# The keys of a unit in three transfers for all heads, in place of three per head, in three attentions on eight cores

## The chip, the cores and the metric

One Trainium2 chip, 8 cores, one launch. Cores 0 to 3 work on one batch element, 4 to 7 on the other, each on 256 of its 1024 rows; no core waits for another. The metric is the device time of the slowest core in microseconds (us). A core has TensorE (PE; its loading of weights is PEld in the profile), VectorE (DVE), ScalarE (ACT), GpSimd (POOL) and SyncE (SP), which here only issues transfers; 16 DMA engines carry them out. Each engine runs its own instructions in order.

## What is computed

A perceiver layer (cross-attention of `x` to a context, a residual, a feed-forward with GELU) and then a decoder layer (masked self-attention, cross-attention to the same context, a feed-forward with ReLU, three layer norms). Width 512, 16 heads of 32. Cut to the attentions:

```
q = (x @ Wq + bq).reshape(b, t, 16, 32);  k, v likewise from inp        # inp: 2048 context rows
attn = softmax(einsum('bthd,bshd->bhts', q, k) / sqrt(32))
x = x + einsum('bhts,bshd->bthd', attn, v).reshape(b, t, 512) @ Wo + bo
...
x = layernorm(x + mha(x, x, x, mask))            # masked self-attention
x = layernorm(x + mha(x, context, context))      # cross-attention
```

Everything is float32 in and out.

## The kernel before, in words

A core projects the context to the keys and values of both cross-attentions, leaves them in DRAM, and then runs three attentions, each followed by its dense part: **attn0** (384 query rows, 2048 keys), **attn1** (256 query rows, 512 keys; a longer branch for other masks is not taken here) and **attn2**, the last attention (256 query rows, 2048 keys). All three are one function, `attention`.

Products of float32 values are made with numbers split into a high and a low part, `k_hi` and `k_lo`. For a score, the 32 dimensions of a head stand three times on the partitions: partitions 0 to 31 of `k_st` hold `k_hi`, 32 to 63 `k_lo`, 64 to 95 `k_hi` again (and three more rows, of -1, from a memset). So each head's keys need three transfers, to 32 partitions each: 256 KB a transfer with 2048 keys, 64 KB with 512.

Heads are worked in **units** of `G` heads: G = 2 in attn0 (8 units), G = 4 in attn1 and attn2 (4 units). The tiles `k_st` and `q_st` have `SLOTS = 3` slots, so unit u and unit u + 3 share one. SP issues, for a unit, `load(u)` (queries L673, keys L678) and `load_values(u)` (L682). Units 0, 1 and 2 are issued at the start, with the bias and the output weights (L687, L689) between units 0 and 1. After that, unit u + 3 is issued when `v_done` tells that unit u's last values have been weighed; all DMAs of SP go through one queue in the order of their issue.

On TensorE a unit has two passes. The **first pass** (`first_pass`, L748) makes tiles of scores of 128 queries by 1024 keys, NS of them per unit (12 in attn0, 4 in attn1, 16 in attn2, head after head), of which VectorE takes the maximum (L942, masked L937). The maxima are turned (L756) and become the three extra rows of `q_st` by a copy of ScalarE (L884). The **second pass** (L779) makes the scores again, transposed and less the maximum, in steps k of 128 keys; ScalarE takes the exponential (L879), GpSimd adds pairs of steps (L731), and TensorE weighs the values and sums up (L790, L794).

The order on TensorE is a plan made ahead (`plan`, `uses`): the first pass of unit 0 goes first; then, within the steps k of unit u's second pass, the tiles of unit u + 1 are interleaved, ahead of need by up to five tiles (`LEAD`). So the first tile of unit u + 2 stands past the middle of unit u + 1's second pass, and the first tile of unit 1 right behind the first step of unit 0's second pass.

Ahead of the first tile of a unit TensorE waits for the unit's queries (`q_loaded`); ahead of the first tile of each head it waits for that head's three transfers (`k_loaded[slot][g]`, 48 = 3 x 16).

Of the kernel before, what the change touches and what calls it, by code (L numbers as in the profile page):

```python
# [15 lines left out]
F32 = mybir.dt.float32  # L16
# [8 lines left out]
P = 128  # L25
# [3 lines left out]
HD = D // HEADS  # L29
# [45 lines left out]
def row_bias(vector, parts=P):  # L75

    return vector.rearrange("(o f) -> o f", o=1).broadcast_to([parts, vector.shape[0]])
# [427 lines left out]
def attention(nc, const, tag, k_parts, q_parts, values, queries, wo, bias, y, masked=False, ahead=None, probs=8, values_slots=2, feed=None):  # L505
# [14 lines left out]
    k_hi, k_lo = k_parts  # L520
    q_hi, q_lo = q_parts
    G = 4 if queries <= 256 else 2
# [8 lines left out]
    SLOTS = 3  # L531
# [55 lines left out]
    with ExitStack() as stack:  # L587
        core = Core(nc, stack, tag)
# [5 lines left out]
        k_st = core.sbuf("k_st", [P, SLOTS, G, S], F32R)  # L594
# [24 lines left out]
        ps_o = core.psum("ps_o", [P, CH])  # L619
        ps_d = core.psum("ps_d", [P, CH])  # L620
        q_loaded = [core.sem(f"q_loaded{s}") for s in range(SLOTS)]
        k_loaded = [[core.sem(f"k_loaded{s}_{g}") for g in range(G)] for s in range(SLOTS)]
        v_loaded = [core.sem(f"v_loaded{s}") for s in range(V_SLOTS)]
        minus_ones = core.sem("minus_ones")
        s_ready = core.sem("s_ready")
# [41 lines left out]
        @block.sync  # L667
        def _(sp):
            def load(u):
                slot = u % SLOTS  # L670
                rows = slice(u * G * HD, (u + 1) * G * HD)
                for part, at in ((q_hi, 0), (q_hi, 1), (q_lo, 2)):
                    sp.dma_start(q_st[at * HD:(at + 1) * HD, slot, :].bitcast(F32).rearrange("d (g q) -> d g q", g=G),  # L673
                                 part[rows, :].rearrange("(g d) q -> d g q", d=HD)).then_inc(q_loaded[slot], 16)
                for g in range(G):
                    head = slice((u * G + g) * HD, (u * G + g + 1) * HD)
                    for part, at in ((k_hi, 0), (k_lo, 1), (k_hi, 2)):
                        sp.dma_start(k_st[at * HD:(at + 1) * HD, slot, g].bitcast(F32), part[head, :]).then_inc(k_loaded[slot][g], 16)  # L678

            def load_values(u):  # L680
                slot = u % V_SLOTS
                sp.dma_start(v_sb[:, slot].rearrange("p g k d -> p g (k d)"),  # L682
                             values[u * G:(u + 1) * G].rearrange("g p f -> p g f")).then_inc(v_loaded[slot], 16)

            load(0)
            load_values(0)
            sp.dma_start(b_row, row_bias(bias)).then_inc(b_loaded, 16)  # L687
            for (weights, _, _), stage, there in zip(to_split, w_stage, w_loaded):
                sp.dma_start(stage, weights.rearrange("(k p) n -> p k n", p=P)).then_inc(there, 16)  # L689
            for u in range(1, SLOTS):  # L690
                load(u)
                if u < V_SLOTS:
                    load_values(u)
            for u in range(UNITS - V_SLOTS):
                sp.wait_ge(v_done, (u + 1) * PAIRS)
                load_values(u + V_SLOTS)
                if u + SLOTS < UNITS:
                    load(u + SLOTS)
            if feed:
                for n in range(len(feed.slots)):  # L700
                    feed.load(sp, n)
# [36 lines left out]
        def _(pe):  # L738
            def first_pass(at, u, n):
                slot, qb, half = u % SLOTS, n // HALVES * TILE_BLOCKS, n % HALVES  # L740
                if n == 0:
                    pe.wait_ge(q_loaded[slot], (u // SLOTS + 1) * 48)
                g = qb * P // queries
                if half == 0 and qb * P % queries == 0:
                    pe.wait_ge(k_loaded[slot][g], (u // SLOTS + 1) * 48)
                for j in range(2):
                    block, keys = (qb, half * 1024 + j * CH) if TILE_BLOCKS == 1 else (qb + j, 0)
                    mm = nc.tensor.matmul(ps_s[:, at, j, :], q_st[0:3 * HD, slot, block * P:(block + 1) * P],  # L748
                                          k_st[0:3 * HD, slot, g, keys:keys + CH], start=True, stop=True)
                mm.then_inc(s_ready, 1)  # L750
# [9 lines left out]
            def use(i):  # L760

                if i >= 2:
                    before = uses[i - 2][0]
                    pe.wait_ge(s_done if before == "tile" else row_done, uses_up_to[i - 2][before])
                if uses[i][0] == "turn":
                    turn_maxima(i % 2, uses[i][1])
                else:
                    first_pass(i % 2, *uses[i][1:])
# [87 lines left out]
            for k in range(KT):  # L856
                if k < KT - 1:
                    pe.wait_ge(o_done, k + 1)
                for r in range(tiles):
                    if k == KT - 1:  # L860
                        pe.wait_ge(last_done, r + 1)
                    rows = slice(r * P, (r + 1) * P)
# [481 lines left out]
def build_program(nc, ins, out):  # L1344
# [16 lines left out]
    with ExitStack() as stack:  # L1361
# [42 lines left out]
        def cross_attend(n, q_parts):  # L1404

            tiles = len(PARTS[n])
            with joined(f"0_{n}", p["W1"], p["W2"], early=0 if tiles * P <= OWN else FeedWeights.STAGES):
                attention(nc, const, f"attn0_{n}", k0, q_parts, v0, tiles * P, p["Wo"], p["bo"], rows[n][:],
                          **({"probs": 4, "values_slots": 1} if tiles * P <= OWN else {}), feed=const["feed"])
                close_and_feed(nc, const, f"ff0_{n}", None, rows[n][:], tiles, p["b1"], p["b2"], ACT.Gelu_apprx_tanh)  # L1410

        def self_attend(chunks):

            tag, S = f"_{chunks}", chunks * CH
            project(nc, const, f"self{tag}", [row_tiles[c * CH // P:(c + 1) * CH // P] for c in range(chunks)], CH, [
                Matrix("T", t["sa_qw"], t["sa_qb"], OWN, q1, live=const["live"][:]), Matrix("T", t["sa_kw"], t["sa_kb"], S, k1),
                Matrix("V", t["sa_vw"], t["sa_vb"], S, (v1,))])
            with ExitStack() as shared:
                wq_hi, wq_lo = (shared.enter_context(nc.sbuf_tensor(f"wq{part}{tag}", [P, KT, D], F32R)) for part in ("hi", "lo"))
                with joined(f"1{tag}"):  # L1420
                    attention(nc, const, f"attn1{tag}", [k[:, 0:S] for k in k1], q1, v1[:, :, 0:S // P * HD], OWN, t["sa_ow"], t["sa_ob"],
                              own, masked=True, ahead=(t["ca_qw"], wq_hi, wq_lo))
                    close_attention(nc, const, f"close{tag}", own, OWN_TILES, (t["g1"], t["be1"]))
                project(nc, const, f"query2{tag}", [row_tiles[:OWN_TILES]], OWN, [
                    Matrix("T", None, t["ca_qb"], OWN, q2, split=(wq_hi, wq_lo))])
# [14 lines left out]
        with joined("2", t["w1"], t["w2"], early=2):  # L1440
            attention(nc, const, "attn2", k2, q2, v2, OWN, t["ca_ow"], t["ca_ob"], own, probs=4, feed=const["feed"])
            close_and_feed(nc, const, "ff1", (t["g2"], t["be2"]), own, OWN_TILES, t["b1"], t["b2"],
                           ACT.Relu, (t["g3"], t["be3"]), out, out_stored)
# [33 lines left out]
```

## Time and profile before

| | |
|---|---|
| runs | 1015.96, 933.49, 939.77 us, median 939.77 |
| profiled execution | 935.75 us, span of its slowest core (core 5) 934.0 us, other cores 916.8 to 933.7 |
| TensorE | busy 789.7 us, 85% of the span |
| VectorE, ScalarE, GpSimd | 45%, 40%, 41% |
| DMA | 117.8 MB, mean 126 GB/s |
| transfers of keys to `k_st` | 144 |

In a timeline row stand the start and the length in us, the engine, the line, the operation, what it writes and reads, how many were merged, and in brackets the idle time of the engine ahead of it with what ended it. "DMA to landing" is the time from the start of an issue on SP to the arrival of its last byte. The granted clock (PEclk) is TensorE's: 1.00 is 2.4 GHz, 0.50 is 1.2 GHz. The attentions lie at about 213 to 450 us (attn0), 589 to 670 us (attn1) and 692 to 856 us (attn2).

### The profile page before, as it was taken

To read this page: it belongs to the slowest core of one execution; us is meant where nothing else is said; L and a number is where in the kernel's file an instruction comes from. 1 tells how busy PE (TensorE), PEld (TensorE's weight loads), DVE (VectorE), ACT (ScalarE), POOL (GpSimd) and SP (SyncE) were. 2 spreads that over 40 slices of the span, in tenths; PEclk is the share of its full clock that TensorE was granted. 3 is DMA by queue.
4 is the path that set the end of the run, shared out by engine and by line. 5 is a ranking of instruction groups with operands and counts; after the bars stand their busy time and mean duration, and the time that the engine had idled before them with its cause. 6 is when DMAs were issued, how large, how long until landed. Compare 5 with 4: busy or idle time off the path is not lost. (4 is left out here: it accounts for less than half of the span.)

```text
span 934.0 us, 11989 instructions; the slowest of 8 cores (916.8 to 934.0 us)
## 1 busy us (share of the span) xinstructions
PE 789.7 (85%) x4631; PEld 533.5 (57%) x4631; DVE 423.6 (45%) x641; ACT 371.8 (40%) x692; POOL 380.6 (41%) x209
## 2 busy tenths in 40 slices
PE   4999999994899999998799868277638899995696
PEld 3877888872444444443589766145433666653585
DVE  1233333233766868670432112244418667603454
ACT  3321212220366566667355141053310566663461
POOL 3600000205355666567233144354336567773331
PEclk9999999995599999999899959577965799998698
DMA  7796865548623344430351053752049936201830
GB/s 198 208 268 207 233 181 143 148 143 212 146 53 87 69 103 104 103 113 1 67 150 66 1 151 137 188 135 71 24 117 259 236 90 145 91 2 25 235 112 23
DMA packets 84016, 117.81 MB, mean 126 GB/s; under 512 B 13552, under 2 KB 50416, under 8 KB 80880
## 3 DMA queue, kind: packets, MB, share of 16 engines
q1 hardware_dynamic: 83952, 116.97, 47.5%
q8 instruction: 39, 0.64, 0.3%
q14 instruction: 25, 0.20, 0.1%
HBM read 84.44 MB, written 32.51 MB: 125 GB/s over the span
## 5 line engine op out<-in xcount | busy, mean ns | idle before, releaser
L731 POOL TENSOR_TENSOR attn_pair<-attn_prob 128x768 f32<-128x768 f32 (+1 forms) x101 | 205.0, 2030 | 131.3 <-ACT attn_prob L879 131.2
L879 ACT ACTIVATE attn_prob<-attn_ps_t 128x384 f32<-128x384 f32 (+1 forms) x416 | 199.1, 530 | 133.5 <-PE attn_ps_t L779 112.6
L942 DVE TENSOR_REDUCE attn_mx<-sums 128x1 f32<-128x1024 f32 x160 | 192.0, 1220 | 104.2 <-PE sums L748 103.7
L748 PE MATMUL sums<-attn_k_st,attn_q_st 96*128 96x512 f32 x352 | 138.9, 496 | 55.1 <-DMA attn_k_st<-k_hi 49.3
L779 PE MATMUL attn_ps_t<-attn_q_st,attn_k_st 99*128 99x256 f32 (+1 forms) x576 | 152.8, 359 | 14.0 <-ACT attn_q_st L884 6.8
L779 PEld LDWEIGHTS attn_ps_t<-attn_q_st,attn_k_st 99*128 99x128 f32 x576 | 96.6, 198 | 102.6 <-ACT attn_prob L879 76.4
L748 PEld LDWEIGHTS sums<-attn_k_st,attn_q_st 96*128 96x128 f32 x352 | 69.4, 228 | 101.5 <-issue 48.4
L494 POOL TENSOR_TENSOR ctx_w_lo<-ctx_w_stage,ctx_w_hi 128x512 fp32r<-128x512 f32 x20 | 26.1, 1334 | 145.0 <-ACT ctx_w_hi L414 135.1
L717 POOL MEMSET attn_k_st<- 3x4096 f32 (+2 forms) x9 | 36.7, 4075 | 88.2 <-POOLq L56 87.8
L446 ACT ACTIVATE ctx_t_hi<-ctx_ps_y,ctx_b_col 128x512 fp32r<-128x512 f32 (+1 forms) x36 | 24.2, 678 | 117.4 <-PE ctx_ps_y L402 86.7
L402 PE MATMUL ctx_ps_y<-ctx_xT_hi,ctx_w_hi 128*128 128x512 f32 (+1 forms) x144 | 57.4, 398 | 12.3 <-POOL ctx_w_lo L494 12.2
L474 DVE SCALAR_TENSOR_TENSOR ctx_t_lo<-ctx_ps_y,ctx_b_col,ctx_t_hi 128x512 fp32r<-128x512 f32 (+1 forms) x36 | 26.3, 736 | 88.5 <-ACT ctx_t_hi L446 88.5
L1332 POOL TENSOR_TENSOR ff_w_lo<-feed,ff_w_hi 128x1024 fp32r<-128x1024 f32 x12 | 30.3, 2526 | 77.6 <-ACT ff_w_hi L1275 77.6
L1314 DVE TENSOR_TENSOR ff_h_lo<-ff_h,ff_h_hi 128x384 fp32r<-128x384 f32 (+1 forms) x32 | 25.3, 792 | 70.9 <-ACT ff_h L1290 70.9
L402 PE MATMUL ctx_ps_y<-ctx_xT_lo,ctx_w_hi 128*128 128x512 f32 (+1 forms) x144 | 56.9, 395 | 0.0
L402 PE MATMUL ctx_ps_y<-ctx_xT_hi,ctx_w_lo 128*128 128x512 f32 (+1 forms) x144 | 56.6, 393 | 0.0
L794 PE MATMUL attn_ps_o<-attn_prob,attn_v_sb 128*32 128x384 f32 x512 | 56.3, 503 | 0.0
L402 PE MATMUL ctx_ps_y<-ctx_w_hi,ctx_xT_hi 128*128 128x512 f32 x128 | 51.4, 402 | 1.9 <-DVE ctx_t_lo L474 1.9
L402 PE MATMUL ctx_ps_y<-ctx_w_hi,ctx_xT_lo 128*128 128x512 f32 x128 | 51.4, 402 | 0.0
L402 PE MATMUL ctx_ps_y<-ctx_w_lo,ctx_xT_hi 128*128 128x512 f32 x128 | 51.4, 401 | 0.0
L884 ACT ACTIVATE attn_q_st<-sums 3x768 fp32r<-3x768 f32 (+1 forms) x16 | 14.5, 906 | 75.1 <-PE sums L756 74.3
L1246 PE MATMUL ff_ps_h<-ff_xT_hi,ff_w_hi 128*128 128x384 f32 (+1 forms) x128 | 42.1, 329 | 2.1 <-DVE ff_xT_lo L1309 2.1
(179 smaller groups left out, 1245.7 us busy)
## 6 DMA issues: line engine op xcount, KB each, us to landing
attn_k_st<-k_hi SPq DMA_DIRECT2D x64, 256.0 KB, 9.8
k_hi<-ctx_t_hi SPq DMA_DIRECT2D x32, 256.0 KB, 4.8
k_lo<-ctx_t_lo SPq DMA_DIRECT2D x32, 256.0 KB, 6.1
v<-ctx_v_out SPq DMA_DIRECT2D x8, 1024.0 KB, 6.2
attn_k_st<-k_lo SPq DMA_DIRECT2D x32, 256.0 KB, 9.0
feed<-in_L_xattn_W SPq DMA_DIRECT2D x16, 512.0 KB, 4.5
attn_v_sb<-v SPq DMA_DIRECT2D x8, 512.0 KB, 5.5
attn_v_sb<-v SPq DMA_DIRECT2D x4, 1024.0 KB, 10.6
```

The source lines that it names most:

```text
L402: mm = nc.tensor.matmul(to, stationary, moving, start=(k == 0 and i == 0), stop=(k == KT - 1 and i == 2))
L474: nc.vector.scalar_tensor_tensor(out=t_lo[:, g, 0:W], in0=ps_y[:, g, 0:W], scalar=b_col[:, m, g:g + 1], in1=t_hi[:, g, 0:W].bitcast(F32), ...
L494: nc.gpsimd.tensor_tensor(w_lo[:, k], w_stage[:, i % 2, k], w_hi[:, k].bitcast(F32), ALU.subtract).then_inc(w_done, 1)
L717: nc.gpsimd.memset(k_st[3 * HD:ROWS, slot].bitcast(F32), -1.0).then_inc(minus_ones, 1)
L731: nc.gpsimd.tensor_tensor(pair[:, (u * PAIRS + p) % PAIR_SLOTS, :], prob[:, slot_of(u, 2 * p), :], prob[:, slot_of(u, 2 * p + 1), :], ALU. ...
L748: mm = nc.tensor.matmul(ps_s[:, at, j, :], q_st[0:3 * HD, slot, block * P:(block + 1) * P], k_st[0:3 * HD, slot, g, keys:keys + CH], start ...
L779: mm = nc.tensor.matmul(to, k_st[0:ROWS, slot, g, k * P:(k + 1) * P], q_st[0:ROWS, slot, g * queries:(g + 1) * queries], start=True, stop= ...
L794: mm = nc.tensor.matmul(out[(2 * i + g) * HD:(2 * i + g + 1) * HD, 0:queries], lefts[g], right[:, g * queries:(g + 1) * queries], start=fi ...
L879: nc.scalar.activation(prob[:, slot_of(u, k), j * BANK:(j + 1) * BANK], ps_t[:, j, 0:BANK], ACT.Exp, scale=SCALE).then_inc(exp_done, 1)
L942: nc.vector.reduce_max(mx[:, u % 2, n:n + 1], tile, AX.X).then_inc(s_done, 1)
L1246: mm = nc.tensor.matmul(ps_h[:, t % 2, 0:W], stationary, moving, start=(k == 0 and j == 0), stop=(k == KT - 1 and j == 2))
L1332: nc.gpsimd.tensor_tensor(lo, feed.place(2 * i + 1), hi.bitcast(F32), ALU.subtract).then_inc(w2_done, 1)
```

## The change

From unit 1 on, `load(u)` issues one transfer of all G heads for each of the three parts, 32 partitions x G x keys; the queries ahead of it stay as they are. Unit 0 keeps its transfers and waits per head, under semaphores of its own. TensorE then waits once per unit for keys, ahead of the unit's first tile and for all heads, in place of once per head.

```diff
-        k_loaded = [[core.sem(f"k_loaded{s}_{g}") for g in range(G)] for s in range(SLOTS)]
+        k_loaded = [core.sem(f"k_loaded{s}") for s in range(SLOTS)]
+        first_loaded = [core.sem(f"first_loaded{g}") for g in range(G)]
...
+                if u > 0:
+                    for part, at in ((k_hi, 0), (k_lo, 1), (k_hi, 2)):
+                        sp.dma_start(k_st[at * HD:(at + 1) * HD, slot].bitcast(F32), part[rows, :].rearrange("(g d) s -> d g s", d=HD)).then_inc(
+                            k_loaded[slot], 16)
+                    return
                 for g in range(G):
                     head = slice((u * G + g) * HD, (u * G + g + 1) * HD)
                     for part, at in ((k_hi, 0), (k_lo, 1), (k_hi, 2)):
-                        sp.dma_start(k_st[at * HD:(at + 1) * HD, slot, g].bitcast(F32), part[head, :]).then_inc(k_loaded[slot][g], 16)
+                        sp.dma_start(k_st[at * HD:(at + 1) * HD, slot, g].bitcast(F32), part[head, :]).then_inc(first_loaded[g], 16)
...
                 g = qb * P // queries
-                if half == 0 and qb * P % queries == 0:
-                    pe.wait_ge(k_loaded[slot][g], (u // SLOTS + 1) * 48)
+                if u == 0 and half == 0 and qb * P % queries == 0:
+                    pe.wait_ge(first_loaded[g], 48)
+                elif u > 0 and n == 0:
+                    pe.wait_ge(k_loaded[slot], (u // SLOTS + (slot > 0)) * 48)
```

What SP issues for unit 1 of the last attention, before (`attn_k_st` is the tile of keys, each row one issue or two alike):

```order
L673 DMA attn_q_st<-q_hi 32x4x256 x2
L673 DMA attn_q_st<-q_lo 32x4x256
L678 DMA attn_k_st<-k_hi 32x2048
L678 DMA attn_k_st<-k_lo 32x2048
L678 DMA attn_k_st<-k_hi 32x2048 x2
L678 DMA attn_k_st<-k_lo 32x2048
L678 DMA attn_k_st<-k_hi 32x2048 x2
L678 DMA attn_k_st<-k_lo 32x2048
L678 DMA attn_k_st<-k_hi 32x2048 x2
L678 DMA attn_k_st<-k_lo 32x2048
L678 DMA attn_k_st<-k_hi 32x2048
```

The same place on SP now, with the next unit's values or queries behind it:

```order
L674 DMA attn_q_st<-q_hi 32x4x256 x2
L674 DMA attn_q_st<-q_lo 32x4x256
L678 DMA attn_k_st<-k_hi 32x4x2048
L678 DMA attn_k_st<-k_lo 32x4x2048
L678 DMA attn_k_st<-k_hi 32x4x2048
L688 DMA attn_v_sb<-v 128x4x512
```

Twelve issues, head after head, have become three, part after part; the queries stay ahead of them and the values behind.

On TensorE, before, the first tile of unit 3 of the last attention and, one head on, the tile of head 1. Names of semaphores in brackets are those of their first owners in the program: `b_loaded2` and `b_loaded3` are here the keys of heads 0 and 1 in slot 0, `w_loaded4` the queries, `w_split` the maxima taken:

```order
L790 MATMUL attn_ps_o<-attn_prob,attn_v_sb 32x256 x7
L748 MATMUL sums<-attn_k_st,attn_q_st 128x512 [waits ctx0_b_loaded2,ctx0_w_loaded4,ctx0_w_split]
L748 MATMUL sums<-attn_k_st,attn_q_st 128x512
L779 MATMUL attn_ps_t<-attn_q_st,attn_k_st 128x256 [waits ctx0_t_hi_done]
...
L790 MATMUL attn_ps_o<-attn_prob,attn_v_sb 32x256 x7
L748 MATMUL sums<-attn_k_st,attn_q_st 128x512 [waits ctx0_b_loaded3,ctx0_w_split]
L748 MATMUL sums<-attn_k_st,attn_q_st 128x512
```

And now (`b_loaded2` is the one semaphore for all keys of slot 0, `first_loaded3` the maxima taken):

```order
L798 MATMUL attn_ps_o<-attn_prob,attn_v_sb 32x256 x7
L756 MATMUL sums<-attn_k_st,attn_q_st 128x512 [waits ctx0_b_loaded2,ctx0_w_loaded4,ctx0_first_loaded3]
L756 MATMUL sums<-attn_k_st,attn_q_st 128x512
L787 MATMUL attn_ps_t<-attn_q_st,attn_k_st 128x256 [waits ctx0_w_done]
...
L798 MATMUL attn_ps_o<-attn_prob,attn_v_sb 32x256 x7
L756 MATMUL sums<-attn_k_st,attn_q_st 128x512 [waits ctx0_first_loaded3]
L756 MATMUL sums<-attn_k_st,attn_q_st 128x512
```

No matmul has moved: the tile of head 1 has lost its wait for keys, and the first tile's wait now stands for the keys of four heads.

## Rows read from the trace of the kernel before

**Rows 1.** Windows: busy us (instructions) of each engine, PEclk, DMA share, GB/s.
```profile
274.00:299.00 25.00, 24.89 (x159) 11.42 (x158) 16.11 (x20) 15.61 (x36) 14.60 (x8) 1.00 0.42 97
764.00:794.00 30.00, 30.00 (x300) 19.48 (x296) 22.55 (x25) 18.80 (x34) 20.74 (x12) 1.00 0.65 154
721.00:734.00 13.00, 8.30 (x29) 5.98 (x29) 6.78 (x12) 6.39 (x7) 6.58 (x2) 0.50 1.01 231
716.00:721.50 5.50, 4.70 (x8) 2.01 (x8) 5.13 (x6) 0.00 (x0) 1.20 (x1) 0.50 1.01 223
405.00:412.00 7.00, 7.00 (x47) 3.18 (x47) 5.79 (x6) 4.41 (x11) 3.80 (x3) 1.00 0.92 329
```

**Rows 2.** Waits: total us, times, longest; the whole span, then 274 to 299.
```profile
PE sums L748 <- DMA attn_k_st<-k_hi: 49.3, 8, 14.0
...
PEld attn_ps_t L779 <- ACT attn_prob L879: 6.8, 15, 0.6
```

**Rows 3.** Line 678, attn2 unit 1: the last issue of keys (ns; start) and landing.
```profile
L678 SPq DMA_DIRECT2D attn_k_st<-k_hi x1: 625/625/625, 717.6 to 717.6; - x1
...
DMA to landing us min/median/max: 17.3/17.3/17.3
```

**Rows 4.** Timeline of PE, attn2, from the first tile of unit 1.
```profile
726.47 1.91 PE L748 MATMUL sums<-attn_k_st,attn_q_st 96*128 96x512 f32 x4
729.23 1.29 PE L779 MATMUL attn_ps_t<-attn_q_st,attn_k_st 99*128 99x256 f32 x4 [0.85 <-ACT attn_prob L879]
...
732.68 1.22 PE L748 MATMUL sums<-attn_k_st,attn_q_st 96*128 96x512 f32 x2 [0.46 <-DVE attn_mx L942]
```

**Rows 5.** Timeline of ACT at the same place.
```profile
727.28 1.28 ACT L879 ACT_TABLE_LOAD   x1
```

**Rows 6.** Attn2 unit 3: timeline of PE, first tile; line 678, last issue and landing.
```profile
781.97 0.73 PE L748 MATMUL sums<-attn_k_st,attn_q_st 96*128 96x512 f32 x2
...
L678 SPq DMA_DIRECT2D attn_k_st<-k_hi x1: 418/418/418, 773.1 to 773.1; - x1
...
DMA to landing us min/median/max: 14.1/14.1/14.1
```

**Rows 7.** The same for attn1, unit 1, then unit 3.
```profile
612.57 2.05 PE L748 MATMUL sums<-attn_k_st,attn_q_st 96*128 96x512 f32 x4 [1.83 <-DMA attn_k_st<-k_hi]
...
L678 SPq DMA_DIRECT2D attn_k_st<-k_hi x1: 419/419/419, 608.2 to 608.2; - x1
...
DMA to landing us min/median/max: 6.7/6.7/6.7
...
635.81 0.76 PE L748 MATMUL sums<-attn_k_st,attn_q_st 96*128 96x512 f32 x1 [6.03 <-DMA attn_k_st<-k_hi]
...
L678 SPq DMA_DIRECT2D attn_k_st<-k_hi x1: 419/419/419, 635.8 to 635.8; - x1
...
DMA to landing us min/median/max: 1.9/1.9/1.9
```

**Rows 8.** The same for attn0, unit 3, then unit 7.
```profile
286.55 0.63 PE L748 MATMUL sums<-attn_k_st,attn_q_st 96*128 96x512 f32 x2
...
L678 SPq DMA_DIRECT2D attn_k_st<-k_hi x1: 736/736/736, 277.9 to 277.9; - x1
...
DMA to landing us min/median/max: 9.3/9.3/9.3
...
389.54 0.63 PE L748 MATMUL sums<-attn_k_st,attn_q_st 96*128 96x512 f32 x2
...
L678 SPq DMA_DIRECT2D attn_k_st<-k_hi x1: 426/426/426, 380.9 to 380.9; - x1
...
DMA to landing us min/median/max: 9.6/9.6/9.6
```

**Rows 9.** Windows behind the pause of attn1's unit 3, columns as above.
```profile
637.50:642.00 4.50, 4.50 (x31) 3.19 (x34) 3.41 (x17) 1.70 (x3) 0.00 (x0) 0.53 0.00 0
642.00:648.00 6.00, 6.00 (x68) 3.54 (x58) 3.76 (x11) 3.07 (x6) 3.45 (x3) 1.00 0.01 3
```

## The prediction

> **What bounds the kernel now.** I read the stages first, then the waits, then the timeline of TensorE around the first tile of each unit. A middle unit of the first attention keeps TensorE busy 24.89 of 25 us and a middle unit of the last one 30.00 of 30, while no other engine passes 23 us in either [rows 1]. So inside the attentions TensorE's program, run in order, sets the pace, and what makes it stand still moves everything behind it. One such wait is already there: 49.3 us in 8 waits of the first pass's matmuls for keys, the longest 14.0 us [rows 2]. The change touches just that wait. So the question is when the last key of a unit lands, against the moment at which TensorE reaches the unit's first tile.
>
> **What the change removes.** For each unit from the second on, three issues on SP stand for 6 (two heads) or 12 (four heads). Over attn0 (7 units of 2 heads), attn1 and attn2 (3 units of 4 heads each) that is 21 + 27 + 27 = 75 issues fewer. At about 0.42 us each where the queue takes them at once (their durations stand with the landings below), SP saves some 31 us. No engine waits for SP's issuing, though, unless small transfers land as fast as they are issued (attn1's last unit, below). Where the bytes set the landing I cost the saving at nothing: between 721 and 734 us the DMA engines are busy throughout and move 231 GB/s [rows 1], and the last issue of that unit lands 17.3 us after it was made [rows 3]. The bytes are the same after the change. The bound from the other side: 9 issues x 0.42 = 3.8 us of an earlier landing; I take 0 and keep the gain for a rival.
>
> **What it adds.** Before, the first tile of a unit needed head 0 alone; now it needs all heads. I go by place, with the last landing of before as the landing of after, plus 0.3 us: the rate with a full queue is 223 GB/s in another stretch [rows 1], and 3.15 MB, four heads' keys, take 14.1 us at 223 and 13.6 at 231, so 0.5 us is the bound. From a landing to the matmul I allow 0.1 us. The wait stands on TensorE ahead of the next step of the second pass, so ScalarE's exps, GpSimd's pair sums and VectorE's maxima all stop behind it.
>
> *Last attention, unit 1.* TensorE reaches the first tile at 726.47 us and does not wait for keys there [rows 4]. The last head's last transfer is issued at 717.6 and lands 17.3 us later, at 734.9 [rows 3]. The new wait is 734.9 + 0.1 - 726.5 = 8.5 us, 8.8 with the slower landing. Some of it is won back: behind the first two tiles TensorE waited 0.85 us for ScalarE, which had its table loaded only at 728.56 [rows 4, 5], and later 0.46 us for VectorE [rows 4]; after a pause of 8 us neither is late. Net 8.8 - 1.3 = 7.5 us. Bounds: 5.5, if twice as much and more is won back, and 9, if nothing is.
>
> *Last attention, unit 2.* Its keys are issued without a wait and land on the old schedule, while TensorE comes some 7 us later: nothing.
>
> *Last attention, unit 3.* Its load is released by the end of unit 0, so it moves along with the delay. Its first tile ran at 781.97, its last landing is 773.1 + 14.1 = 787.2 [rows 6]: 5.3 us, 5.6 with the slower landing. TensorE has next to no slack here (30.00 of 30), so I take off only 0.4: 5.2. Then the clock. In attn1 a pause of 6.03 us ends at 635.81 [rows 7]; behind it the granted clock is 0.53 between 637.5 and 642.0, the lower level of 1.2 GHz, and 1.00 from then on [rows 9]. The new pause is nearly as long and comes at the full clock. Six microseconds at the lower level do little more than half their work, so a fall costs up to 3 us; I take 2, with 0 as the bound. Together 7.2 us, bounds 4.5 and 9.
>
> *Attn1.* Unit 1: TensorE had waited 1.83 us for head 0 and went on at 612.57; the last landing is 608.2 + 6.7 = 614.9 [rows 7], so 2.4 us more. Unit 2 then comes later than its old landing: nothing. Unit 3: head 0 released TensorE at 635.81, the last transfer landed at 635.8 + 1.9 = 637.7 [rows 7]. Landing 1.9 us after the issue, these transfers of 64 KB come as fast as they are issued; with three issues in place of twelve the queue's rate decides, and the keys come up to 1 us sooner. I take 636.8, so 1.0 us more. Sum 3.4, bounds 1.5 and 5 (no earlier landing).
>
> *Attn0.* Units 1 and 2 are loaded at the start, long enough ahead. The loads of units 3 to 7 are released by the end of the unit three before, all alike: unit 3 has its first tile at 286.55 and its last landing at 277.9 + 9.3 = 287.2, unit 7 at 389.54 and 380.9 + 9.6 = 390.5 [rows 8]. So about 0.8 us at five places, 1.1 with allowance and slower landing: 5.5 us. In such a unit TensorE waits 15 times for ScalarE, 6.8 us in all [rows 2], 0.45 us each; behind a pause the next of these is gone. I win back 0.55 at each place: 2.8 us net, bounds 0.5 and 6.
>
> **Sum.** 7.5 + 7.2 + 3.4 + 2.8 = 20.9 us. The profiled execution took 935.75 us, 1.75 more than its span of 934.0; the median of the runs shown, 939.77, lies 4.0 us above it. 935.75 + 20.9 is **957 us**. All lower bounds give 12 us, all upper ones 29; as they will not all fall to one side, the forecast's own range is 949 to 964.
>
> One rule speaks against the change. The rows first: with the keys under way, 32 partitions a transfer, the queue moves 231 GB/s; with feed weights over 128 partitions it moves 329 [rows 1]. The Trainium skill, "SBUF — State Buffer", section "Door 1: The DMA port swizzle", says that partitions 0 to 31 and 32 to 63 reach the same 8 of 16 ports, about 218 GB/s, and partitions from 64 on the other 8. By it a longer run of bytes into one such group overlaps less with the next: an estimate from its figure is 14.4 us for 3.15 MB in place of 13.6, some 3 us over the whole kernel, and a sum of about 960. The rows lie 6% above its figure, which agrees with a limit of that kind without showing it.
>
> **Rivals.**
> *Larger transfers run faster* (0.12). If keys in pieces of 0.5 and 1 MB moved at the feed weights' 329 GB/s [rows 1], 3.15 MB would take 9.6 us, not 13.6. The last attention's unit 1 then lands at 731 (3 us net) and unit 3 at 783 (1 us, no fall of the clock), attn0's five land ahead of their tiles, attn1 keeps about 2: 6 us, 942 us, not slower by 2%. For it: fewer and larger pieces. Against: the DMA engines are already busy throughout at 231 GB/s, so it is not for want of issues. It decides from about 300 GB/s. The Trainium skill, "DMA: Bandwidth & Descriptors", section "Rules for kernel authors", is on its side: many small transfers are to be joined into one large one.
> *The pauses are mostly won back* (0.17). Every place falls to its lower bound, the clock stays up: 5.5 + 4.5 + 1.5 + 0.5 = 12 us, 948 us. For it: in attn0 TensorE waits 0.45 us at a time for ScalarE anyway [rows 2]. Against: TensorE's 30.00 of 30 in the last attention.
> *Keys land later, or the clock falls more often* (0.14). If the joined transfers land 2 us later in the last attention's two places and 0.7 in attn0's five, that is 7.5 us; one more fall of the clock like that of [rows 9] adds 3: 967 us. For it: 32 partitions a transfer at the lower of the two rates. Against: the bytes and their queue stay.
> *No loss at all* (0.02). Fewer issues bring keys sooner only in attn1's unit 3, by 1 us or so; if every pause vanished besides, the kernel would end near 935 us. For that the last key would have to land ahead of 726.5 us in the last attention, 8.4 us sooner than it does.
>
> **How the numbers follow.** The forecast holds 0.55. Its own range of 949 to 964, taken out to the second and third rival, is 946 to 968 and holds 8 in 10. Slower by over 2% (about what a measurement of this kernel can tell from no change) begins at 954.5 us, from the profiled time: three quarters of the forecast, 0.41, and the third rival's 0.14, together 0.55. Faster by over 2% has 0.02 at most, from the last rival. The remaining 0.43 is within 2%.
>
> **What would show it.** The first pass's waits for keys should grow from 49.3 us by about 20, with 8 to 9 us ahead of the last attention's unit 1 and 5 to 6 ahead of its unit 3, the granted clock at the lower level for a while behind the latter, and five waits of about 1 us in attn0. Issues of keys should fall from 144 to 69, and the last of a unit should land where the last of its heads did, within a microsecond. The prediction is wrong if keys land well sooner (the 329 GB/s were right), if the pauses are there but the attentions take no longer (won back), or if attn0's units grow by much over 1 us each (later landings, or a lower clock there).

## The result and the profile after

The changed kernel took 965.5 us (median of 966.58, 959.08, 964.5 and 1015.59), the kernel before, with one more run beside it, 941.9. Now and then a die runs a whole execution at a lower clock, as in the fourth of these and on cores 0 and 1 of the profiled e4 below; such runs are left out of the comparisons, and of e4 the mean span is taken over cores 4 to 7. The other three runs of each kernel average 963.4 and 939.1 us. The ratio is 1.026 with a 95% interval of 1.014 to 1.037: slower beyond noise, but whether by more than 2% is not settled. The profiled execution is the one of 966.58 us. Its slowest core is again core 5, with a span of 964.7 us against 934.0: 30.7 us more, where the forecast had 20.9.

The rows that answer to [rows 2] come from the waits over the whole span (total us, times, longest):

```profile
PE sums L756 <- DMA attn_k_st<-k_hi: 74.4, 13, 14.3
```

It was 49.3 us in 8 waits, so the waits for keys grew by 25.1 us, in five more places. The next rows are the timeline of PE in the changed kernel, at the first tile of a unit: last attention, unit 1 and unit 3 [rows 4, 6], attn1 units 1 and 3 [rows 7], attn0 unit 3 [rows 8]. In brackets stands the idle time before it:

```profile
746.47 2.05 PE L756 MATMUL sums<-attn_k_st,attn_q_st 96*128 96x512 f32 x4 [8.17 <-DMA attn_k_st<-k_hi]
...
810.00 1.19 PE L756 MATMUL sums<-attn_k_st,attn_q_st 96*128 96x512 f32 x2 [7.12 <-DMA attn_k_st<-k_hi]
...
621.74 1.62 PE L756 MATMUL sums<-attn_k_st,attn_q_st 96*128 96x512 f32 x3 [6.96 <-DMA attn_k_st<-k_hi]
...
649.52 1.19 PE L756 MATMUL sums<-attn_k_st,attn_q_st 96*128 96x512 f32 x2 [7.25 <-DMA attn_k_st<-k_hi]
...
286.69 0.70 PE L756 MATMUL sums<-attn_k_st,attn_q_st 96*128 96x512 f32 x2 [1.04 <-DMA attn_k_st<-k_hi]
```

Before, the first two and the last had no wait for keys at all, and the two of attn1 had 1.83 and 6.03. Line 678 in the last attention: unit 3's last joined issue (ns, start in us) and its landing, then the first and the last of unit 1's three, which both read `k_hi`:

```profile
L678 SPq DMA_DIRECT2D attn_k_st<-k_hi x1: 429/429/429, 789.4 to 789.4; - x1
...
DMA to landing us min/median/max: 20.5/20.5/20.5
...
L678 SPq DMA_DIRECT2D attn_k_st<-k_hi x2: 642/784/927, 721.0 to 723.0; - x2
...
DMA to landing us min/median/max: 15.3/19.3/23.4
```

The last key of unit 1 lands at 723.0 + 23.4 = 746.4, and TensorE goes on at 746.47. The forecast's picture holds: TensorE stands until the last head is there. The windows around unit 3 show what is left to explain and what follows the pause (busy us and instructions of each engine, PEclk, DMA share, GB/s):

```profile
788.00:810.00 22.00, 14.88 (x149) 9.51 (x145) 13.57 (x17) 8.73 (x17) 12.33 (x8) 0.89 0.89 193
798.00:806.00 8.00, 4.87 (x49) 2.96 (x47) 5.81 (x9) 3.26 (x6) 6.16 (x5) 0.94 1.00 204
805.00:815.30 10.30, 5.30 (x28) 3.54 (x28) 1.22 (x1) 1.63 (x4) 3.07 (x2) 0.50 0.17 35
815.30:830.00 14.70, 14.70 (x151) 9.58 (x150) 9.94 (x9) 9.54 (x18) 7.46 (x4) 1.00 0.28 93
```

From 798 to 806 the DMA engines are busy throughout and move keys at 204 GB/s. The same stretch of the same unit's keys in the kernel before, not shown above:

```profile
776.00:784.00 8.00, 8.00 (x88) 4.96 (x80) 6.88 (x10) 4.96 (x10) 5.75 (x4) 1.00 1.01 228
```

Full engines there too, but 228 GB/s. At these rates 3.15 MB take 13.8 us before and 15.4 after, so the lower rate alone would make the joined keys land 1.6 us later (an estimate from the two windows). Behind the pause the clock lies at 0.50 until 815.3, as was forecast; 5.30 us of TensorE's work run at half speed, which costs some 2.65 us.

**How places are compared.** The slowest core is another one from run to run, and its span differs by 10 us between runs of the same kernel; the mean span of the eight cores differs less (920 to 927 us for the kernel before). So I measure, on every core of a profiled execution, the time from the first tile of one unit to the first tile of the next, take off what the kernel before needs on the same core, and average over the eight cores. The table gives these differences in us; the last column is the mean span less that of the profiled kernel before (925.3). That is one execution: the runs of the kernel before beside the experiments average 923.1 (with e1 to e4), 925.0 (e5, e6, e7, e9), 923.3 (f1, f2, e10) and 924.2 (e11). So the last column is good to some 2 us, and the columns of places decide.

| | attn0 units 1 to 7 | attn1 units 1 to 3 | attn2 unit 1 | unit 2 | unit 3 | mean span |
|---|---|---|---|---|---|---|
| forecast | 2.8 | 3.4 | 7.5 | 0 | 5.2, then 2 by the clock | 20.9 |
| changed kernel, core 5 alone | 3.9 | 8.0 | 8.4 | 0.9 | 7.2 | 30.7 |
| changed kernel | 1.6 | 7.1 | 9.9 | -0.6 | 5.9 | 26.6 |
| e1_one_wait_small | 0.9 | 5.1 | 7.6 | -0.6 | 4.7 | 18.6 |
| e2_join_attn2 | 0.3 | -1.6 | 9.7 | -1.0 | 5.9 | 13.5 |
| e3_join_attn0 | 3.1 | -0.5 | 0.0 | 0.5 | 0.0 | 4.1 |
| e4_join_attn1 | -0.3 | 6.4 | 0.0 | 0.9 | 1.1 | 7.9 (cores 4 to 7) |
| e5_pairs | 0.0 | 3.1 | 1.9 | -0.8 | 0.1 | 5.2 |
| e6_last_unit_apart | 1.4 | 5.0 | 9.1 | -1.0 | 0.0 | 12.2 |
| e7_part_order | 2.5 | 6.2 | 9.2 | -1.1 | 5.9 | 22.7 |
| f1_small_by_part | 2.5 | 6.3 | 9.3 | -1.2 | 5.8 | 22.2 |
| f2_small_reordered | 0.4 | 5.8 | 7.7 | -1.1 | 4.4 | 20.3 |
| e9_early_release | 0.1 | -4.2 | 0.0 | 0.2 | 0.0 | -4.7 |
| e10_joined_early_release | -0.1 | 0.8 | 9.8 | -1.0 | 0.0 | 10.2 |
| e11_release_and_order | 0.0 | -5.8 | 0.0 | 0.1 | 0.0 | -8.5 |

What is left out (the start, the stretches between attentions, the end) differs by up to 3.6 us either way.

### The profile page after: what moved, and what is told of

Read it like the earlier page. It is cut to its first block and busy times, and to the rows that moved or that the text cites. A ratio compares the mean times of both kernels' runs of the same rounds, so it can differ in the third digit from the quotient of the medians.

```text
span 964.7 us, 11889 instructions; the slowest of 8 cores (940.8 to 964.7 us)
## 1 busy us (share of the span) xinstructions
PE 796.4 (83%) x4631; PEld 537.1 (56%) x4631; DVE 426.4 (44%) x641; ACT 371.5 (39%) x692; POOL 380.8 (39%) x209
## 5 line engine op out<-in xcount | busy, mean ns | idle before, releaser
L756 PE MATMUL sums<-attn_k_st,attn_q_st 96*128 96x512 f32 x352 | 142.2, 507 | 77.9 <-DMA attn_k_st<-k_hi 74.4
L787 PE MATMUL attn_ps_t<-attn_q_st,attn_k_st 99*128 99x256 f32 (+1 forms) x576 | 154.8, 364 | 11.2 <-ACT attn_prob L887 5.6
L787 PEld LDWEIGHTS attn_ps_t<-attn_q_st,attn_k_st 99*128 99x128 f32 x576 | 99.5, 203 | 98.6 <-ACT attn_prob L887 72.3
L1322 DVE TENSOR_TENSOR ff_h_lo<-ff_h,ff_h_hi 128x384 fp32r<-128x384 f32 (+1 forms) x32 | 25.3, 793 | 70.4 <-ACT ff_h L1298 70.4
L798 PE MATMUL attn_ps_o<-attn_prob,attn_v_sb 128*32 128x256 f32 x640 | 44.2, 393 | 0.0
## 6 DMA issues: line engine op xcount, KB each, us to landing
attn_k_st<-k_hi SPq DMA_DIRECT2D x14, 512.0 KB, 10.3
```

The source lines that it names most:

```text
L787: mm = nc.tensor.matmul(to, k_st[0:ROWS, slot, g, k * P:(k + 1) * P], q_st[0:ROWS, slot, g * queries:(g + 1) * queries], start=True, stop= ...
L798: mm = nc.tensor.matmul(out[g * HD:(g + 1) * HD, 0:queries], lefts[g], right[:, g * queries:(g + 1) * queries], start=first and i == 0, st ...
L1322: nc.vector.tensor_tensor(h_lo[:, t % HR, :], h[:, t % 2, :], h_hi[:, t % HR, :].bitcast(F32), ALU.subtract).then_inc(h_done, 1)
```

## The experiments

**Theory A:** the cost is the coarser wait alone. **Theory B:** the wait makes most of it, and the joined transfers land later besides. The first run separates the wait from the size of a transfer, the next three the places.

**e1_one_wait_small**, against the changed kernel:

```diff
-                    for part, at in ((k_hi, 0), (k_lo, 1), (k_hi, 2)):
-                        sp.dma_start(k_st[at * HD:(at + 1) * HD, slot]..., part[rows, :]...).then_inc(k_loaded[slot], 16)
+                    for g in range(G):
+                        for part, at in ((k_hi, 0), (k_lo, 1), (k_hi, 2)):
+                            sp.dma_start(k_st[at * HD:(at + 1) * HD, slot, g]..., part[head, :]).then_inc(k_loaded[slot], 16)
...
-                    pe.wait_ge(k_loaded[slot], (u // SLOTS + (slot > 0)) * 48)
+                    pe.wait_ge(k_loaded[slot], (u // SLOTS + (slot > 0)) * 48 * G)
```

> Keys come in three transfers per head again, as before, but TensorE waits once per unit for all heads of it, as after the change. Theory A (the cost is the coarser wait alone; the size of a transfer does not matter): the time of the changed kernel, ratio to before 1.025, waits of the first pass for keys about 74 us, and in the first masked attention unit 1 still lands 13 to 17 us after its first issue. Theory B (the wait makes most of it, and the large transfers land later besides): ratio 1.017 to 1.020, some 6 us less than the changed kernel, waits about 68 us; attn1 grows by 3 to 4 us over its units and not by 8, the last attention's unit 1 waits about 8 us and its unit 3 about 5, where the last key of unit 3 lands some 20.4 us after the first issue and not 21.5.

Measured: 956.1 and 959.0 us, against a mean of 933.8 for five runs of before on the same chip. By the slowest core this is 1.025, which is A's figure, not to be told from the changed kernel, and above what B expected. The mean spans are 943.9 and 945.4, that is 18.6 and 20.1 us over the profiled kernel before and 20.8 and 22.3 over the 923.1 of its own chip; the changed kernel's three runs lie 26.6, 22.4 and 25.3 over the profiled one. So whole spans tell the two apart only roughly, and the waits and places have to. Its waits and its first tiles of the last attention's units 1 and 3:

```profile
PE sums L757 <- DMA attn_k_st<-k_hi: 60.9, 8, 12.4
```

```profile
732.19 2.05 PE L757 MATMUL sums<-attn_k_st,attn_q_st 96*128 96x512 f32 x4 [7.04 <-DMA attn_k_st<-k_hi]
...
791.66 1.19 PE L757 MATMUL sums<-attn_k_st,attn_q_st 96*128 96x512 f32 x2 [4.28 <-DMA attn_k_st<-k_hi]
```

Waits of 7.0 and 4.3 us in place of 8.2 and 7.1, and 60.9 us in all, not A's 74 nor B's 68. So the coarser wait makes 0.9 + 5.1 + 7.6 + 4.7 = 18.3 us of the places' growth, and joining adds the rest. A alone falls; B's mechanism stands, though it missed the ratio and attn1's growth (5.1, expected 3 to 4).

**e2_join_attn2, e3_join_attn0, e4_join_attn1**: the changed kernel with `PIECE` heads in a transfer and a wait for each piece; 1 is as before, G as after the change.

```diff
+        PIECE = G if G == 4 and not masked else 1        # e2; e3: G if G == 2 else 1; e4: G if masked else 1
-                    for part, at in ((k_hi, 0), (k_lo, 1), (k_hi, 2)):
+                    for c in range(G // PIECE):
+                        for part, at in ((k_hi, 0), (k_lo, 1), (k_hi, 2)):
...
-                elif u > 0 and n == 0:
-                    pe.wait_ge(k_loaded[slot], ...)
+                elif u > 0 and half == 0 and qb * P % (PIECE * queries) == 0:
+                    pe.wait_ge(k_loaded[slot][g // PIECE], ...)
```

> Only the last attention takes its keys joined, with one wait; the first two have them per head as before. If the places add up: the last attention's growth in the changed kernel, 8.4 + 0.9 + 7.2 = 16.5 us, so a span about 16 us over before on core 5 (core 5 was 934.0, so about 950), with two waits of 8 to 9 and 6 to 7 us and a fall of the granted clock behind the second. If part of this growth was handed down from delays in the earlier attentions: under 12 us.

> Only the first attention takes its keys joined. If the places add up: about 4 us over before by its units on core 5, perhaps 3 more up to the next attention, so 4 to 7 us on the span. Waits of about 1 us ahead of units 3 to 7. If the joined transfers of two heads cost nothing beyond scatter: 0 to 2 us.

> Only the masked attention takes its keys joined. If the places add up: about 8 us over before on core 5 (3.4 at unit 1, 0.9 at unit 2, 3.7 at unit 3), of which 3.4 was the forecast. Theory B says that units 1 and 2 land some 3 us later than per head, with the stretch in which they load moving about 180 GB/s and not 250. If the 8 us were a delay handed down from attn0: 3 to 4 us here.

Measured: 951.7, 946.3 and 953.6 us. In the attention that each joins, the units grow by 14.6, 3.1 and 6.4 us, together 24.1, against 23.9 for all three at once: the places add up, and nothing is handed down from one attention to the next. The spans that were expected of core 5 did not come (932.7 in e2, below before's 934.0), as core 5 is not the slowest in every run. All three ran on one chip with e1, so joined and small stand side by side: last attention unit 1 9.7 against 7.6, unit 3 5.9 against 4.7, attn1 6.4 against 5.1, attn0 3.1 against 0.9. In attn1, unit 2's keys land 14.1 us behind their first issue in e4 and 10.3 in e1, later as B said; unit 1's only 0.5 us later (14.4 and 13.9). The shares are right to a microsecond or so: attn1 of e2, which is as before, reads -1.6.

The 3.1 of attn0 is mostly two cores: 0 and 5 grow by 9.1 and 8.7 us, the other six by 1.2 on average. In e3 core 5 waits for keys four times in attn0's units 3 to 7, 5.9 us in all and 2.3 at most, and its granted clock lies at 0.50 from 340.9 to 351.2 us. Falls of the clock from attn0's third unit on, 3.4 to 10.2 us long and each at a pause for keys of 1.3 to 2.3 us, came on three cores of e3, two each of the changed kernel, e7 and f1, and one of e1. None came where attn0 waits per head (before, e2, e4, e5, e9, e11), nor in e6, f2 and e10. So joining costs 4.6 us beyond the wait in attn1 and attn2, and in attn0 between 0.7 (the changed kernel's 1.6 against 0.9) and 2.2: 5 to 7 us in all.

**e5_pairs**: `PIECE = 2 if G == 4 else 1`.

> In the attentions of four heads the keys come joined by pairs of heads, six transfers of a unit in place of three or twelve, with a wait for each pair; the first attention has them per head. If the cost hangs on how much must land ahead of the first tile: in the last attention half of a unit's keys lands some 6.5 us ahead of the rest, so unit 1 waits 2 to 3 us (10 in the changed kernel, mean of the cores), unit 3 not at all, attn1 takes 2 to 3 us more over its units and not 7; the mean span of the cores 5 to 6 us over before, that is 0.5 to 0.6%, and the ratio within 1%. If each pause cost the same whatever its length (the clock, the engines started anew): some 15 us over before, 1.6%.

Measured: 942.8 and 934.2 us, beside a median of 938.1 for before. The mean span is 5.2 us over before in the profiled run, as expected, but 0.6 in the other, so by whole runs pairs are not told from before. By places: unit 1 of the last attention +1.9, unit 3 +0.1, attn1 +3.1. The cost hangs on how much must land ahead of the first tile, not on the pause as such. The first tile of unit 1:

```profile
734.59 1.62 PE L759 MATMUL sums<-attn_k_st,attn_q_st 96*128 96x512 f32 x3 [2.13 <-DMA attn_k_st<-k_hi]
```

**e6_last_unit_apart**: only the last attention's last unit is taken back.

```diff
-                if u > 0:
+                if u > 0 and not last_apart(u):        # last_apart: G == 4 and not masked and u == LAST
...
-                if u == 0 and half == 0 and qb * P % queries == 0:
-                    pe.wait_ge(first_loaded[g], 48)
+                if (u == 0 or last_apart(u)) and half == 0 and qb * P % queries == 0:
+                    pe.wait_ge(first_loaded[g], 48 if u == 0 else 96)
```

> The changed kernel, but the last unit of the last attention has its keys per head with a wait per head. If that unit's pause costs its wait and the fall of the clock behind it: no wait of 5 to 7 us there, no stretch at the lower clock between 800 and 820 us, and the mean span of the cores 7 to 9 us under the changed kernel's 950. If the fall of the clock comes anyway: 5 to 6 us under, with the lower clock still there.

Measured: 946.1 us, mean span 12.2 over before and 14.4 under the changed kernel, more than expected: 5.9 at the unit and 2.9 behind its first tile, as expected, but also 2.1 in attn1 and 3.5 in small shares elsewhere, where the two kernels are alike. The pause is gone, and so is the fall of the clock:

```profile
785.00:800.00 15.00, 15.00 (x153) 10.01 (x152) 11.10 (x14) 9.44 (x18) 11.01 (x8) 1.00 0.49 108
800.00:815.00 15.00, 15.00 (x146) 9.48 (x144) 11.46 (x11) 9.31 (x18) 9.74 (x5) 1.00 0.42 141
```

This holds on all eight cores: in the 10 us from unit 3's first tile the granted clock is 1.00 on every core here and in the kernel before, and 0.70 to 0.83 in the changed kernel, 0.76 on average. So 10 x 0.24 = 2.4 us is about the clock's share at this place, and the pause is its cause. In e1, where the pause is shorter, the mean is 0.73: the fall comes with the coarser wait, joined or not.

**e7_part_order**: why do joined transfers land later? The three in another order.

```diff
-                    for part, at in ((k_hi, 0), (k_lo, 1), (k_hi, 2)):
+                    for part, at in ((k_hi, 0), (k_hi, 2), (k_lo, 1)):
```

> The changed kernel with the three joined transfers of a unit in another order: partitions 0 to 31, then 64 to 95, then 32 to 63. If the joined transfers land later because neighbours in the queue write to the same half of the ports (partitions 0 to 31 and 32 to 63): the last key of a unit in the last attention lands 1 to 2 us sooner than in the changed kernel, and its units 1 and 3 grow over before by about 7.6 and 4.7 us (mean of the cores) in place of 9.9 and 5.9. If it is the size of a transfer, whatever its partitions: 9.9 and 5.9 again, within 0.7.

Measured: 957.9 us, units 1 and 3 at 9.2 and 5.9, a full stretch at 202 GB/s. In the last attention the order of joined transfers is worth nothing that shows. In attn0, where a joined transfer has 512 KB, the median packet of 8 KB falls from 621 ns (changed kernel) to 591, but attn0 does not grow less (2.5 against 1.6). And this did not settle the question: at 204 GB/s a transfer of 1 MB keeps the 16 DMA engines on one group of 32 partitions for 5 us, whatever comes next.

**f1_small_by_part and f2_small_reordered**, against e1, tell it apart: small transfers, but all of one group of partitions behind one another, or small ones with another neighbour.

```diff
-                    for g in range(G):
-                        for part, at in ((k_hi, 0), (k_lo, 1), (k_hi, 2)):
+                    for part, at in ((k_hi, 0), (k_lo, 1), (k_hi, 2)):                 # f1
+                        for g in range(G):
...
+                        for part, at in ((k_hi, 0), (k_hi, 2), (k_lo, 1)):             # f2
```

> Transfers per head and one wait for all heads, but in another order: all heads' keys for partitions 0 to 31 first, then all for 32 to 63, then all for 64 to 95. So the transfers are small and the queue still writes to one group of 32 partitions for a long time, as joined ones make it. If the group of partitions makes the joined transfers slow: a packet of 8 KB takes about 645 ns as with joined transfers (575 per head in the usual order), 9 us of full DMA engines bring 1.86 MB of keys and not 2.06, and the last attention's units 1 and 3 grow by 9.1 to 9.9 and 5.9 us (mean of the cores). If it is the size of a transfer: 575 ns, 2.06 MB, and 7.6 and 4.7 us.

> Transfers per head and one wait for all heads, each head's three in the order partitions 0 to 31, 64 to 95, 32 to 63. If it helps to have different groups under way at once, and neighbours in the queue decide which: packets of 8 KB at 575 ns or some 10 to 20 ns less, and the units' last landing up to 0.5 us sooner. If the order is nothing: as per head in the usual order, 575 ns, growth of 7.6 and 4.7 us in the last attention.

Measured: 959.8 and 957.8 us. Windows of 8 us in the middle of the last attention's unit 3's keys, first e1, then f1:

```profile
780.00:788.00 8.00, 7.38 (x72) 4.66 (x72) 6.94 (x8) 4.34 (x8) 5.36 (x3) 1.00 1.03 225
```

```profile
797.00:805.00 8.00, 6.07 (x66) 3.65 (x58) 6.87 (x10) 3.95 (x8) 5.72 (x4) 1.00 1.03 209
```

The same 12 transfers of 256 KB, the same full engines, and 209 GB/s in place of 225 only because the order changed. Over all eight cores the median packet of 8 KB of that unit's keys took 575 ns before, 586 in e1 and 575 in f2, but 642 in f1, 649 in the changed kernel, 644 in e7 and 629 with pairs. Units 1 and 3 of f1 grow by 9.3 and 5.8, like joined ones, and those of f2 by 7.7 and 4.4, like e1. So it is not the size of a transfer that makes joined keys late but the long block that goes to one group of 32 partitions: 24 packets on each of 16 engines times 74 ns (649 less 575) is 1.8 us for a unit's 3.15 MB. One thing is not separated: with the group of partitions the tensor that is read changes too (`k_hi`, `k_lo`, `k_hi`), so that it is the writing and not the reading is argued. The order of f2 is worth a little: unit 3's keys land 19.0 us behind their first issue against 19.4 in e1, and in attn0 the median packet takes 553 ns against 574.

**e9_early_release**: against the kernel *before*. With the places known, the release is the next question: the loads of unit u + 3 wait for the last values of unit u, though the second pass reads queries and keys last.

```diff
-                sp.wait_ge(v_done, (u + 1) * PAIRS)
-                load_values(u + V_SLOTS)
                 if u + SLOTS < UNITS:
+                    sp.wait_ge(t_ready, 2 * (u + 1) * KB)
                     load(u + SLOTS)
+                sp.wait_ge(v_done, (u + 1) * PAIRS)
+                load_values(u + V_SLOTS)
```

> The kernel before, but queries and keys of unit u + 3 are loaded when the second pass of unit u, their last reader, is done, and no longer wait for the last of its values. If the wait of 6.03 us ahead of attn1's unit 3 is set by this release: it falls by the time between the two, 1.5 to 3 us, and the mean span of the cores by as much, 0.2 to 0.3%. If the values of unit u + 2, which now come behind, are late: a new wait for values and no gain.

Measured: 927.2 us, ratio to before 0.988 (0.985 to 0.990), and a mean span 6.8 us under before. The distance to attn1's unit 3 falls by 5.6 us (mean of the cores), twice what I expected, since the issue comes 5.2 us earlier (14.4 us behind unit 1's first tile and not 19.6). No wait for values took its place. Its waits for keys:

```profile
PE sums L749 <- DMA attn_k_st<-k_hi: 42.8, 9, 13.1
```

**e10_joined_early_release**: the same edit on the changed kernel.

> The changed kernel with the earlier release of queries and keys (when the second pass of the unit three before is done). With this release the last keys of a unit landed 4 us ahead of its first tile in the first attention and 1.7 us ahead in the last one's unit 3, per head. So if the cost of joining is lateness against the tile and nothing else: no pause is left in units 3 to 7 of the first attention, none or under 1 us ahead of the last attention's unit 3 and no fall of the clock there, while unit 1 of the last and of the masked attention, which are loaded at the start, keep theirs (about 9.5 and 3.5 us): the mean span of the cores some 11 to 13 us under the changed kernel and 12 to 15 over before, ratio to before about 1.015. If joining costs at every unit whatever the margin: 5 us under the changed kernel, about 1.02.

Measured: 944.7 us, ratio to before 1.012 (1.008 to 1.016), some 10.5 us over before by the mean span of its four runs, less than the 12 to 15 expected. The pauses of attn0 are gone, as the last keys land 3 to 4 us ahead of the tile; in the last attention's unit 3 they land 0.9 us ahead, and there is no pause either, with the clock at 1.00 behind its first tile on all cores:

```profile
795.71 0.73 PE L757 MATMUL sums<-attn_k_st,attn_q_st 96*128 96x512 f32 x2
```

Unit 1 keeps its 9.8 us, as its keys are loaded at the start and no release can bring them forward. The same joined transfers cost nothing that shows where they land ahead of their tile, and the whole wait where they do not.

**e11_release_and_order**: e9 with the order of f2, in all three attentions and unit 0 too.

> The kernel before with the earlier release of queries and keys, and each head's three transfers in the order partitions 0 to 31, 64 to 95, 32 to 63. The release alone gave a ratio of 0.988 and a mean span of the cores 7 us under before. If a better mix of partition groups in the queue is worth something where TensorE still waits for keys (unit 0 of each attention, attn1's units): 0.5 to 1.5 us more, ratio 0.986 to 0.988. If those waits are set by something else (the bytes ahead in the queue, the release): the ratio of the release alone, 0.987 to 0.989.

Measured: 929.5 us over 12 runs, ratio 0.996 (0.993 to 0.999); the mean span is 5.8 us under before, against 6.8 for e9. Both expected ranges missed. The two intervals do not meet, though the kernels differ only in the order of three transfers, on different chips; the fall at attn1's unit 3 is the same, 5.5. What holds in both is a kernel faster than the kernel before, and so than the changed one, by 0.4 to 1.2%, and no gain from the order that shows, although the median packet of 8 KB took 551 ns here and 567 in e9.

## Why the prediction was right, and where it was not

It said 957 us with 946 to 968; 965.5 came, inside this range but 8.5 us off. The profiled execution, 966.58, lies outside the forecast's own range of 949 to 964 and almost on the 967 of the rival that had 0.14. So the wait, its places and its sign were right, but the number held by the width of the range: every place but attn0 and unit 2 came out above its term. Of the signs named ahead, keys' waits grew by 25.1 us and not 20, and unit 3's was 7.12 and not 5 to 6.

- **What bounds, and what is removed.** Right. The waits for keys moved everything behind them. Issues of keys fell to 69, and no gain shows but 0.5 us at attn1's unit 3.
- **Last attention, unit 1 (7.5).** The wait was sized well: with small transfers and the coarser wait it is 7.6 (e1). The changed kernel has 9.9 (8.4 on core 5).
- **Unit 2 (nothing).** Right: -0.6.
- **Unit 3 (5.2, and 2 for the clock).** 4.7 with the wait alone, 5.9 in the changed kernel; the clock's 2 was 2.4 on average and 2.65 on core 5.
- **Attn1 (3.4).** The term furthest off: 7.1, and 8.0 on core 5. Unit 1 (2.4) is 2.7 with the wait alone and 4.2 with joined transfers. Unit 3 (1.0) is 2.7 in the changed kernel: I took core 5's 1.9 us between first tile and last landing [rows 7], while the mean of the cores is 3.1, and I took off 0.9 for fewer issues, where the keys came only 0.5 sooner. On core 5 the lower clock adds to it. From unit 2's first tile on, in the changed kernel, where the clock had not risen since 590 us:

```profile
629.00:637.80 8.80, 8.24 (x38) 5.47 (x41) 4.59 (x25) 3.40 (x5) 0.00 (x0) 0.50 0.01 2
```

  and in the kernel before, behind the same tile:

```profile
619.00:628.00 9.00, 7.43 (x65) 4.60 (x67) 5.61 (x30) 4.28 (x7) 2.54 (x2) 1.00 0.01 3
```

  In the changed kernel unit 0's work, which releases unit 3's load, runs here at half the clock, and the load is issued 21.3 us behind unit 1's first tile and not 18.1. On the mean of the cores this delay is 0.2 us. It cannot be put down to the change: in the kernel before, cores 1 and 2 stay at 0.50 for 16 us behind unit 1's first tile, as cores 3, 4 and 5 do in the changed kernel.
- **Attn0 (2.8).** 1.6 on average, 0.9 with the wait alone. Core 5 has 3.9, of which a fall of its clock to 0.50 from 340.8 to 344.2 us, behind unit 5's first tile, makes some 1.7.

The step that failed is "with the last landing of before as the landing of after, plus 0.3 us". The wait alone, which is what that step left, gives 18.3 us by places, near the forecast's 18.9 without the 2 for the clock; the keys' later landing adds 5 to 7, which the forecast had at nothing but the 0.3 a place. Against the joined transfers the prediction had one paragraph on a rule, and what it warned of came. The rows first: 222 to 228 GB/s with mixed groups of partitions (before, e1, f2, e6's last unit), 202 to 209 with one group at a time (e2, e7, f1, the changed kernel), at full engines. The Trainium skill, "SBUF — State Buffer", section "Door 1: The DMA port swizzle", says that partitions 0 to 31 reach 8 of 16 ports, about 218 GB/s at best and 189 for a transfer of 1 MB. The rates with one group at a time lie between the two, which agrees with a limit of that kind and does not show the ports. My estimate from it was 3 us over the whole kernel, about half of what e1 to e4 show. The rows ahead of the prediction could not tell, as the small transfers there mix the groups.

Of the rivals, "keys land later, or the clock falls more often" is the one that came true in part: 2 us later at the last attention's unit 1 (9.7 against 7.6) and 1.2 at unit 3, 0.1 to 0.4 at each of attn0's five, and more falls of the clock, in attn0 on two cores of eight. "Larger transfers run faster" is refuted: 204 GB/s, not 329. For it stood the Trainium skill, "DMA: Bandwidth & Descriptors", section "Rules for kernel authors", which has many small transfers joined into one and says that under 64 KB mostly overhead is paid. The pieces here have 64 to 256 KB, and joining them gained nothing but that 0.5 us. "Mostly won back" is refuted by the places, 23.9 us and not 12, and by the clock, which fell.

## What to carry to other kernels

A transfer that several consumers share is as late as its last byte: before joining, set the landing of the last piece against the first use of the first, at every place, and on more than the slowest core. Where it lands ahead, joining cost nothing that showed (e10); where it does not, it costs most of the difference, can bring a lower clock behind the pause, and loses the rate that mixed partition groups had. Ask first what releases a load: moving a release to the last real reader gained more here than any shape of the transfers (e9).

## What the runs showed of the hardware that was not expected

With 16 full DMA engines, 12 transfers of 256 KB moved 225 GB/s when the groups of partitions 0 to 31, 32 to 63 and 64 to 95 took turns, and 209 when each group came in one block; the median packet of 8 KB went from 586 to 642 ns by order alone. For joined transfers of 1 MB the order made next to no difference (649 and 644 ns), for those of 512 KB some (621 and 591). In attn0 the granted clock fell to 0.50 for 3.4 us or more at pauses of 1.3 to 2.3 us, on some cores and not on others: core 1 of the changed kernel paused for 2.7 us and kept 1.00. Why three groups in turn reach only 228 GB/s, though 128 partitions at once reached 329 [rows 1], stays open, as does what the order is worth in e11.
